# Summing four classes' weighed slots on TensorE and making one one-hot slot of each on ScalarE, in a quantile graph layer on 8 cores

## What was changed

For classes 1 to 4 `sum_slots` goes away: GpSimd's products, one per slot, are each multiplied by W1 on TensorE and summed in the PSUM bank of the hidden layer (26 slots, two halves each, float32). Class 0 is summed by a tree of adds on GpSimd into a narrower `agg`. The last slot of one chunk of each of classes 1 to 4 is made by ScalarE as relu(key - (s - 1.5)), where the key of a chosen neighbour is the highest one. The items of TensorE and ScalarE are put in a new order: the sums are before the output of columns 128-511, and the coefficients of the top-8 columns after it.

```diff
@@ constants
+SUMMED_BY_PE = (1, 2, 3, 4)
+BY_AGG = min(CLASSES[k][0] for k in SUMMED_BY_PE)
+BY_ACT = {7: 1, 9: 1, 11: 1, 12: 1}
-         *rows(2), ("nodes", 0), ("counts", 2), *coefficients(0), *coefficients(1), *rows(3), *gathers(2), ("counts", 3),
-         *rows(4), *coefficients(2), *gathers(3), ("counts", 4), *coefficients(3), *gathers(4), *coefficients(4), *coefficients(TOP)]
+         *gathers(1), *rows(2), ("nodes", 0), ("counts", 2), *coefficients(0), *coefficients(1), *hots(2), *rows(3), *gathers(2),
+         ("counts", 3), *hots(3), *rows(4), *coefficients(2), *gathers(3), ("counts", 4), *hots(4), *coefficients(3), *gathers(4),
+         *coefficients(4), ("first", 0), ("sum", 1), ("sum", 2), ("sum", 3), ("itself", 0), ("sum", 4), ("output", 0), *coefficients(TOP), ("output", 1)]
@@ GpSimd, sum_class
-                        steps.link(pool.tensor_tensor(slots_of(side(k, c.most), c.cols, piece), slots_of(side(k, i), c.cols, piece),
+                        steps.did(pool.tensor_tensor(slots_of(side(k, c.most), c.cols, piece), slots_of(side(k, i), c.cols, piece),
...
-                pool.engine_nop().then_inc(class_weighed, 1)
+                if n in SUMMED_BY_PE:
+                    steps.wait()
+                    pool.engine_nop().then_inc(class_weighed, 1)
+                    return
+
+                weighed, left_slots = side(k, c.most), c.weighed
+                while left_slots > 1:
+                    steps.wait()
+                    half, left_slots = left_slots // 2, left_slots - left_slots // 2
+                    to = weighed[:, 0:half * c.cols] if left_slots > 1 else agg[:, c.first:c.end]
+                    steps.did(pool.tensor_tensor(to, weighed[:, 0:half * c.cols],
+                                                 weighed[:, left_slots * c.cols:(left_slots + half) * c.cols], ALU.add))
+                steps.wait()
+                pool.engine_nop().then_inc(classes_summed, 1)
@@ VectorE
+                dve.tensor_scalar(peak[:, :], count_i[:, 0:max(c.slots for c in KLASS)], -1.0, 0.5, ALU.mult, ALU.add).then_inc(peaks_set, 1)
...
-                    for s in range(a, b):
+                    for s in range(a, b - BY_ACT.get(i, 0)):
...
-            def sum_slots(k):
-
-                c = KLASS[k]
-                dve.wait_ge(class_weighed, k + 1)
-                dve.tensor_reduce(agg[:, c.first:c.end], side(k, c.most)[:, 0:c.weighed * c.cols].rearrange("p (s j) -> p j s", j=c.cols),
-                                  AX.X, ALU.add).then_inc(classes_summed, 1)
...
-            sum_slots(0)
...
-            sum_slots(3)
-            top8(TOP_UNTIL[5] + 1500)
-            sum_slots(4)
             top8(TOP_UNTIL[6])
             finish_earlier()
@@ TensorE
                 pe.wait_ge(onehot_made, i + 1)
+                if i in BY_ACT:
+                    pe.wait_ge(hot_by_act, ACT_CHUNKS.index(i) + 1)
...
+                elif kind == "first":
...
+                    to_hidden(general, 0, HALF, start=True)
+                elif kind == "itself":
+                    pe.wait_ge(gather_copied, len(CHUNKS))
+                    to_hidden(own, 0, HALF)
+                elif kind == "sum":
+                    c = KLASS[i]
+                    pe.wait_ge(class_weighed, SUMMED_BY_PE.index(i) + 1)
+                    for s in range(c.weighed):
+                        summed_slot = to_hidden(side(i, c.most)[:, s * c.cols:(s + 1) * c.cols], c.first, c.end)
+                elif kind == "output":
+                    if i:
+                        pe.wait_ge(classes_summed, 1)
+                        pe.wait_ge(summed, 1)
+                        summed_slot = to_hidden(agg, 0, BY_AGG)
+                    summed_slot.then_inc(hidden_made, 1)
+                    for n, (piece, _) in enumerate(PIECE_OF):
+                        if piece == i:
+                            mlp_second(n)
@@ ScalarE
+            def one_hots_by_act(i):
...
+                if FREE_AFTER[i]:
+                    act.wait_ge(gathered, FREE_AFTER[i])
+                for n in range(made - BY_ACT[i], made):
+                    s = b - made + n
+                    hot, keys_of = to[:, :, :, n * c.cols:(n + 1) * c.cols], key_t[:, :, :, c.first:c.end]
+                    assert s == c.slots - 1
+                    last = act.activation(hot, keys_of, ACT.Relu, bias=peak[:, s - 1:s])
+                last.then_inc(hot_by_act, 1)
```

More of the change, by code:

```diff
@@ L246 @@
 TOP_PLAN = top_plan()
+BY_ACT = {7: 1, 9: 1, 11: 1, 12: 1}
+ACT_CHUNKS = []
 def made_slots(i):
@@ L281, in coefficients, with hots @@
     return [("coefs", i) for i, chunk in enumerate(COEFS) if chunk[0] in classes]
+def hots(k, *chunks):
+    return [("hot", i) for n, i in enumerate(i for i, chunk in enumerate(CHUNKS) if chunk[0] == k)
+            if BY_ACT.get(i) and (not chunks or n in chunks or (n > 1 and 1 in chunks))]
 def mixed(first, second):
@@ L290, in rows @@
     return [("row", (r, m)) for m in range(first, end)]
-ITEMS = [("own", 0), *rows(1, 0, 2), ("counts", 0), *gathers(TOP), *rows(1, 2), *gathers(0), ("counts", 1), *gathers(1),
-         *rows(2), ("nodes", 0), ("counts", 2), *coefficients(0), *coefficients(1), *rows(3), *gathers(2), ("counts", 3),
-         *rows(4), *coefficients(2), *gathers(3), ("counts", 4), *coefficients(3), *gathers(4), *coefficients(4), *coefficients(TOP)]
+ITEMS = [("own", 0), *rows(1, 0, 2), ("counts", 0), *gathers(TOP), *rows(1, 2), *gathers(0), ("counts", 1), *hots(1),
+         *gathers(1), *rows(2), ("nodes", 0), ("counts", 2), *coefficients(0), *coefficients(1), *hots(2), *rows(3), *gathers(2),
+         ("counts", 3), *hots(3), *rows(4), *coefficients(2), *gathers(3), ("counts", 4), *hots(4), *coefficients(3), *gathers(4),
+         *coefficients(4), ("first", 0), ("sum", 1), ("sum", 2), ("sum", 3), ("itself", 0), ("sum", 4), ("output", 0), *coefficients(TOP), ("output", 1)]
+ACT_CHUNKS = [i for kind, i in ITEMS if kind == "hot"]
+assert ACT_CHUNKS == sorted(ACT_CHUNKS) and set(ACT_CHUNKS) == set(BY_ACT)
 NODES_AFTER = sum(kind == "counts" for kind, _ in ITEMS[:ITEMS.index(("nodes", 0))])
@@ L338, in program @@
         slot_key = sb("slot_key", [P, PATTERN], F16)
+        peak = sb("peak", [P, max(c.slots for c in KLASS)], F32)
         node_i, node_f = sb("node_i", [P, TILES], I32), sb("node_f", [P, TILES], F32)
@@ L373, in program @@
         own = sb("own", [P, HALF], F32)
-        agg = sb("agg", [P, HALF], F32)
+        agg = sb("agg", [P, BY_AGG], F32)
         found = sb("found", [P, FOUND], F32)
@@ L418, in program @@
         mask_widened, mask_turned = sem("mask_widened"), sem("mask_turned")
+        peaks_set, hot_by_act = sem("peaks_set"), sem("hot_by_act")
         own_gathered, own_placed = sem("own_gathered"), sem("own_placed")
@@ L947, in _ @@
             top8(TOP_UNTIL[4])
-            sum_slots(1)
             sort(3, LAST_CHUNK[4])
@@ L952, in _ @@
             top8(TOP_UNTIL[5])
-            sum_slots(2)
             sort(4, 0)
-            sum_slots(3)
-            top8(TOP_UNTIL[5] + 1500)
-            sum_slots(4)
             top8(TOP_UNTIL[6])
@@ L1239, in _ @@
                     coefs(i)
[L1240 to L1258, removed]
+                elif kind == "first":
+                    pe.wait_ge(weights_loaded, 16 * 5)
+                    pe.wait_ge(general_cleared, 1)
+                    pe.wait_ge(general_passed, 1)
+                    to_hidden(general, 0, HALF, start=True)
[16 more added lines that the diff above has]
+                            mlp_second(n)
         @block.scalar
@@ L1357, in copy_gathered @@
                 act.copy(side(k, 0)[:, a * c.cols:a * c.cols + n], gather_ps[i % 2][:, 0:n]).then_inc(gather_copied, 1)
+            def one_hots_by_act(i):
+                k, a, b = CHUNKS[i]
+                c = KLASS[k]
+                to = homes[i].rearrange("p (t h n) -> p t h n", t=TILES, h=2)
+                made = made_slots(i)
+                act.wait_ge(peaks_set, 1)
+                act.wait_ge(sorted_copied, (c.range + 1) * TILES)
+                if FREE_AFTER[i]:
[6 more added lines that the diff above has]
+                last.then_inc(hot_by_act, 1)
             def copy_counts(r):
@@ L1421, in _ @@
                     copy_gathered(i)
+                elif kind == "hot":
+                    one_hots_by_act(i)
                 elif kind == "coefs":
                     copy_coefs(i)
-            act.wait_ge(weights_loaded, 16 * 5)
-            for i in range(len(MLP_BLOCKS)):
-                relu(i)
+                elif kind == "output":
+                    act.wait_ge(weights_loaded, 16 * 5)
+                    for n, (piece, _) in enumerate(PIECE_OF):
+                        if piece == i:
+                            relu(n)
 _INS = ["x", "adj", "nodemask", "L0_gnn_W1", "L0_gnn_b1", "L0_gnn_W2", "L0_gnn_b2"]
```

## The program it belongs to

```python
# per graph: x (1024, 64), adj (1024, 1024); here mask is all ones
h = relu(layernorm(x))
# every second neighbour of a node of high degree is dropped, symmetrically -> nd (1024, 1024) bool
vals = where(nd[..., None], h[None, :, :], inf)
s = sort(vals, axis=neighbours)              # per node and channel
for tau, w in ((0.25, 0.25), (0.5, 0.5), (0.75, 0.25)):
    pos = tau * (nv - 1)                     # nv: neighbours left
    agg += w * (s[floor(pos)] + frac * (s[ceil(pos)] - s[floor(pos)]))
out = h + agg
y = relu(out @ W1 + b1) @ W2 + b2            # W1 (64, 128), W2 (128, 64)
return x + y * mask
```

## Baseline

| what | value |
|---|---|
| time, median of 3 runs (range) | 182.74 us (182.34 to 184.17) |
| the profiled execution: its own time, span of its slowest core | 181.66 us, 179.9 us |
| busy: DVE / PE / ACT / POOL | 87% / 72% / 43% / 31% of the span |
| VectorE's share of the chain that ended last | 51%; TensorE 27%, ScalarE 10%, GpSimd 5% |
| VectorE one-hots of the classes (L804) | 26 instructions, 12.2 us, mean 525 ns |
| ScalarE activation of 1024 elements per partition (L1276) | 1026 ns |
| sums on VectorE (L875), five: the first and the last | 0.96 us at 131.0 us, 0.68 us at 158.9 us |
| GpSimd products (L523) | 17 instructions, mean 575 ns |
| last two output stores issued by GpSimd | 174.75 us and 176.01 us |

### One profiled run, no edit

One profiled execution on the slowest core, in us unless ns is written; L12 is line 12 of the kernel. 1 busy time (PEld: TensorE's weight loads), 2 busy tenths in 40 slices (PEclk: granted clock), 3 DMA queues, 4 the chain that ended last, 5 costly groups with the idle time before them and its releaser, 6 DMA issues.

```text
span 179.9 us, 4206 instructions; the slowest of 8 cores (179.1 to 179.9 us)
## 1 busy us (share of the span) xinstructions
PE 129.1 (72%) x1474; PEld 94.1 (52%) x1474; DVE 156.4 (87%) x745; ACT 77.8 (43%) x184; POOL 55.4 (31%) x127
## 2 busy tenths in 40 slices
PE   3259999735983999948999986999956608694040
PEld 1035666324572655728866974986845407553030
DVE  3199999786559999999999999999999999999920
ACT  2124686999449242850112953852831301203010
POOL 8831000009001992000000027757410403202742
PEclk9999999999699699996999996999999985569655
DMA  6898000000000000000000001100000000000000
GB/s 194 250 324 239 18 2 0 0 0 4 2 2 9 0 4 2 0 0 4 0 5 0 0 4 22 24 18 4 2 4 0 5 0 0 0 4 2 29 15 15
DMA packets 3336, 5.42 MB, mean 30 GB/s; under 512 B 1904, under 2 KB 2032, under 8 KB 3312
## 3 DMA queue, kind: packets, MB, share of 16 engines
q1 hardware_dynamic: 2208, 2.49, 4.9%
q10 hardware_dynamic: 592, 2.10, 3.8%
q0 software_dynamic: 512, 0.53, 1.2%
HBM read 4.85 MB, written 0.26 MB: 28 GB/s over the span
## 4 chain that ended last, share of the span: by engine, by line
DVE 51%; PE 27%; ACT 10%; issue 5%; POOL 5%; DVEq 0%; POOLq 0%; ACTq 0%
DVE early L825 17%; DVE early L857 9%; DVE found L855 6%; PE pair L1000 5%; PE pair L1149 5%; ACT adj_in L1288 4%; DVE adj_in L804 4%; PE pair L997 4%; DVE adj_in L782 3%; PE pair L1179 3%; DVE edge_t L782 2%; DVE edge_t L804 2%; PE pair L1172 2%; DVE adj_in L778 2%; DVE agg L875 2%
## 5 line engine op out<-in xcount | busy, mean ns | idle before, releaser
L825 DVE TENSOR_TENSOR early<-early 128x116 f32<-128x116 f32 (+14 forms) x130 | 36.9, 344 | 0.8
L1149 PE MATMUL pair<-adj_in,feat_hi 128*64 128x240 f16 (+7 forms) x144 | 23.7, 336 | 8.5 <-DVE adj_in L804 8.2
L1061 PE MATMUL pair<-perm,key 128*128 128x304 f16 (+3 forms) x256 | 29.1, 276 | 0.0
L1061 PEld LDWEIGHTS pair<-perm,key 128*128 128x128 f16 x256 | 23.9, 102 | 4.7 <-issue 0.7
L1149 PE MATMUL pair<-adj_in,feat_lo 128*64 128x240 f16 (+7 forms) x144 | 23.5, 334 | 0.0
L534 POOL DMA_INDIRECT x_in<-in_x,node_at x8 | 9.4, 1180 | 40.3 <-ACT mask_at L1367 38.2
L857 DVE MATCH_REPLACE8 early<-found,early 128x89 f32<-128x89 f32 (+23 forms) x107 | 19.6, 195 | 0.0
L855 DVE MAX8 found<-early 128x8 f32<-128x139 f32 (+22 forms) x155 | 18.7, 189 | 0.0
L523 POOL TENSOR_TENSOR early<-early,coef 128x72 f32<-128x72 f32 (+11 forms) x17 | 9.8, 575 | 25.0 <-DVEq L829 24.1
L1149 PEld LDWEIGHTS pair<-adj_in,feat_hi 128*64 128x64 f16 x144 | 9.7, 120 | 11.6 <-DVE adj_in L804 6.9
L611 DVE TENSOR_SCALAR_CACHE_REDUCE early<-adj_in 128x1024 f16<-128x1024 f32 x8 | 9.4, 1216 | 5.7 <-POOL adj_in L497 5.7
(11 more groups left out here) (156 smaller groups left out, 271.7 us busy)
## 6 DMA issues: line engine op xcount, KB each, us to landing
adj_in<-in_adj SPq DMA_DIRECT2D x4, 512.0 KB, 8.0
adj_in<-in_adj ACTq DMA_DIRECT2D x4, 512.0 KB, 12.7
x_in<-in_x SPq DMA_DIRECT2D x1, 256.0 KB, 17.4
x_in<-in_x,node_at POOLq DMA_INDIRECT x8, 2.7
out<-centred,node_at POOLq DMA_INDIRECT x8, 2.1
w<-in_L_gnn_W SPq DMA_DIRECT2D x3, 32.0 KB, 8.8
bias<-in_L_gnn_b SPq DMA_DIRECT2D x1, 32.0 KB, 7.9
mask_u<-in_nodemask ACTq DMA_DIRECT2D x1, 1.0 KB
```

The lines of the kernel that those rows point to most:

```text
L825: step.did(dve.tensor_tensor(slots_of(side(k, to), c.cols, piece, by), slots_of(side(k, a), c.cols, piece), slots_of(side(k, b), c.cols, p ...
L1061: last = pe.matmul(sorted_ps[n % 2][:, 0:2 * (b - a)].rearrange("p (h j) -> p h j", h=2), key[:, t, m * P:(m + 1) * P], perm[:, t, :].rear ...
L1149: last = pe.matmul(gather_ps[i % 2][h * C:(h + 1) * C, own_cols:n], part[:, t, :], source[:, t, h, :], start=t == 0 and part is feat_hi an ...
```

## Forecast, written ahead of the run

VectorE was taken to lead from about 90 us, then TensorE; of 9.2 us taken off VectorE about 3.1 arrive, so 182.7 less 3.1 gives 179.6 us, range 177.2 to 182.2 us.

## On the chip

| | before | after |
|---|---|---|
| time, median of 5 runs each (range) | 182.74 us (182.34 to 184.17) | 187.36 us (185.5 to 188.56) |
| the profiled execution: its own time, span of its slowest core | 181.66 us, 179.9 us | 187.63 us, 185.6 us |
| busy: DVE / PE / ACT / POOL | 87 / 72 / 43 / 31% | 80 / 70 / 45 / 30% |
| share of the chain: DVE / PE | 51 / 27% | 22 / 48% |

The account below looks back on a forecast made before the run.

Parts of the forecast that it names:

- VectorE leads and becomes 9.2 us lighter, so the last gather comes 5.9 us earlier: VectorE from about 90 us on: sums shed 6.8 us, one-hot slots 2.4; class 4's gather moves from 148.3 to 142.5 us.
- The one-hot slots made as relu cost ScalarE 1.3 to 1.9 us each, mostly in idle time: ScalarE: four slots taken from VectorE, about 1.3 to 1.9 us each, mostly in time when ScalarE idles.
- 104 matmul instructions through W1 take 7.2 us, and the general and own features 3.6 us: TensorE from 146.3 us: 0.07 us per instruction; hidden layer of columns 128 to 511 complete at 157.1 us, not 162.1.
- The coefficients, moved behind the first outputs, again take 5.7 us: Tail, after W2 and relu: top-8 coefficients take 5.7 us as before; VectorE's weighing starts near 165.1 us, not 168.2.
- The strongest way to end slower: Tail: clock stays half, sums exceed 10 us, relu slots delay class 3 and 4 gathers by 1.9 us; 184.6 us.
- the side case that the prediction named: Tail: TensorE's clock stays high, the sums take some 5 us and the gain is near 5 us.
- the sum: Whole kernel: about 3.1 of VectorE's 9.2 us arrive; 182.7 less 3.1 is 179.6 us.

## Afterwards

### Why the prediction was wrong

The forecast was a gain of 3.1 us, 182.7 to 179.6 us; measured was a loss of 4.6 us, to 187.4 us. The main cause of the measured outcome: on four of the eight cores the matmuls by which TensorE makes the top-8 coefficients, or the signal of the last of them, are held up while GpSimd issues six indirect stores. On the slowest core ScalarE waited 8.6 us for the second chunk of coefficients, where the four undisturbed cores waited 1.1 us; the held-up cores set the time. With only the first store made to wait for the coefficients, the time fell from 187.4 to 180.7 us; with the new order alone, and no other part of the change, it was 191.1 us against 182.5 us.

Point by point:

- **VectorE leads and becomes 9.2 us lighter, so the last gather comes 5.9 us earlier: held in the main.** It became 7.2 us lighter (156.4 to 149.2 us busy on core 6), and the gather of the last class began at 142.8 us there, forecast 142.5 us.
- **The one-hot slots made as relu cost ScalarE 1.3 to 1.9 us each, mostly in idle time: the cost held** (1.37 to 1.90 us). With the stores held back they were worth about 2 us of the time.
- **104 matmul instructions through W1 take 7.2 us, and the general and own features 3.6 us: both too long.** They took 6.1 us (5.07 and 1.02 us) and 2.2 us (1.13 and 1.03 us), at a granted clock of 1.00, which is the 2.4 GHz level, in this now unbroken stretch. The hidden layer was complete at 154.9 us on core 6, forecast 157.1 us.
- **The coefficients, moved behind the first outputs, again take 5.7 us: this is the step that failed.** The duration was read from a stretch in which GpSimd issued nothing, and put into one in which it issues six stores. On the undisturbed core 6 they took 4.8 us, from the first matmul to the end of the last copy; on cores 0 to 3 12.0 to 12.5 us. VectorE's weighing of the top-8 results, forecast for 165.1 us, began at 161.9 us on core 6 and at 173.7 us on core 3.
- **The strongest way to end slower was the wrong one.** It named a clock at half in the sums and gathers delayed by ScalarE. The clock rose, and the last gather came when it was forecast. What cores 4 to 7 did, 4.3 to 6.8 us faster, is near the side case that the prediction named: clock high, gain near 5 us.

That the kernel with the first store held back lands at 180.7 us, near the forecast, does not bear the sum out: the cheaper W1 stretch and the late stores, which the sum did not have, work against each other.

Not all that the slowest core lost is that one wait. Core 3's page puts 6% of its span, 11 us, on "another core or an unknown queue": the 8.63 us, and 2.44 us at 106.8 us, while GpSimd gathers x by eight indirect DMAs. The W1 stretch began at 151.3 us on core 3 and at 147.1 us on core 6. Cores 1 and 2 have the earlier wait on their chains too (2.39 and 2.33 us); what it costs by itself was not tried.

The trace of the kernel before held the warning. Its page shows core 6, but the chain of waits of core 0 has these pieces (start us, us, what):

```profile
105.45 2.38 another core or an unknown queue
...
110.91 2.80 another core or an unknown queue
...
114.27 2.33 another core or an unknown queue
```

They fall in or just behind the time in which GpSimd gathers x by eight indirect DMAs (105.0 to 115.3 us on that core). In that trace ScalarE has such waits, of 1.7 to 2.8 us, on each of cores 0 to 3 and on none of cores 4 to 7. Core 0 ended level with the others (179.4 us), so they cost nothing that shows. Anyone who moves a chain between TensorE and ScalarE into the company of such DMAs has to price it by these waits.

How far the reason goes: that the stores cause the hold-up, and that it lasts as long as they do, is shown. With six stores under way ScalarE waited 8.2 to 8.6 us on the held-up cores, with a wait of GpSimd after the third store 4.0 to 4.3 us, with all stores behind the coefficients 1.0 to 1.5 us, with plain stores by SyncE 1.0 to 1.5 us. What in the chip passes it on is open. The Trainium skill says on the page "SBUF — State Buffer", in "SBUF: two separate sides", that only the port pair of GpSimd and VectorE causes contention among engines and that TensorE never waits there. By that rule the place is not TensorE's access to SBUF; no run here looked further. Why four cores suffer and the other four don't, and why these were cores 0 to 3 in one set of runs and 4 to 7 in another, was not tried either.

One rival for the reason is left. The four cores that are held up are also the ones whose trace is incomplete. After the change cores 0 to 3 have 98 to 105 of the 256 completion signals of GpSimd's sixteen indirect DMAs on record, cores 4 to 7 have all 256, and in every trace here, of both kernels and all six experiments, one half lacks signals and only its cores have waits of this kind over 1.5 us. The pages of core 3 and of core 6 show it by the time to landing, which core 3 does not have:

```profile
out<-centred,node_at POOLq DMA_INDIRECT x8
```

```profile
out<-centred,node_at POOLq DMA_INDIRECT x8, 2.1
```

So at least the recording on that half loses events where GpSimd's DMAs are. Every run here has spans and clocks from such a record; whether the hold-up is there without the recording is not shown.

### What to carry to other kernels

When a stage is moved, look at what else runs at its new place, GpSimd's indirect DMAs above all: a duration holds only in the company in which it was measured. Read the chain of waits of a core in each half of the chip, not only that of the slowest core: a wait on "another core or an unknown queue" in a program whose cores don't talk is a warning, even where it costs nothing. Compare also how complete the records of the halves are. And a part of a change that only works together with another (here the sums on TensorE and the later coefficients) has to be judged with all that the other part brings: with the coefficients back in front of the sums nothing was held up, and the kernel still took 185.6 us against 182.2 us.

### What the runs showed of the hardware

- On four cores of a chip, TensorE matmuls and their signals were held up while GpSimd's indirect stores were under way: the signal of a chunk of 44 small matmuls came 5.9 us after its last row, and 0.5 to 1.1 us after the last packet of six stores. The other four cores ran the same overlap with a wait of 1.1 us. On one chip it was cores 0 to 3, on another cores 4 to 7. ScalarE's wait for that signal was 8.2 to 8.6 us with six stores under way and 4.0 to 4.3 us with three. All these times come from recorded executions, and the records of the held-up cores are incomplete.
- Stores of the same 32 KB as plain DMAs from SyncE held up nothing: ScalarE waited 1.0 to 1.5 us for the second chunk.
- GpSimd issued most of its indirect stores of 128 rows 1.22 to 1.34 us apart; eight in a row took 10.2 us. The row of the last of six ended at 169.0 us and its packets at 169.9 us. The Trainium skill, "Perfetto Trace Analysis", section "DMA Instruction — SWDGE (GPSIMD)", says that the profiled end of such an instruction is the last descriptor written and not the end of the transfer, and the trace agrees.
- TensorE's granted clock was 0.50 to 0.68 in a tail of short stretches with waits between them, and 1.00 in 8 us of matmuls without a break; the same 112 W1 products took 7.71 us there, and 9.55 us where the coefficients stood in front of them and the granted clock began at 0.50 to 0.60.
